# Bucket mixing of two head pairs at once, on two row tiles of 64 buckets

## The chip, the cores and the metric

The program runs on one Trainium2 chip, on all 8 of its cores, each with the same instructions and its own data. A core has a matrix engine (PE), a vector engine (DVE), a scalar engine (ACT), a general engine (POOL) and a queue engine (SP) that here only issues transfers. Each engine works through its own instructions in order; they meet at semaphores. The metric is the device time of the slowest core in microseconds (us), the median over runs.

## What is computed

The input is x (4 batches, 2048 tokens, 256 features), layer-normed. Added to x are an attention layer with 16 heads of 64 (4 look at neighbouring buckets, 12 are the sorted, Sinkhorn-like kind) and a mixture-of-experts layer with 64 experts and two shared ones. The part that this case is about is the 12 sorted heads, cut here to what matters:

```python
bq, bk, bv = ...                      # (heads, 64 buckets, 32 tokens, 64)
feats = concat([bq.sum(2), bk.sum(2)])            # one row a bucket
R = softmax(relu(einsum('bud,bdv->buv', feats, sort_w)))   # (64, 64) gate a head
bk_r = einsum('buv,bvtd->butd', R, bk)            # buckets mixed by the gate
bv_r = einsum('buv,bvtd->butd', R, bv)
dots = einsum('buie,buje->buij', bq, concat([bk_r, bk], axis=2)) * 64 ** -0.5
out  = einsum('buij,buje->buie', softmax(dots), concat([bv_r, bv], axis=2))
```

The experts' layer is, for each of 64 experts, `silu(x @ W1 + B1) @ W2 + B2` times the token's weight for that expert (zero outside its top 8), and the same without a weight for the shared experts.

## The kernel before

A core takes one batch and half of its tokens: 1024 tokens, 32 of the 64 buckets of 32 tokens. Since `R` mixes buckets and not features, the kernel mixes the normed input by the gate first and projects the mixed rows to keys and values after. All products but a few are done in about float32 by splitting each operand into a high part (rounded to fp32r) and the rest, with three products each (`passes`, L559 to L561).

The heads go in pairs p = 0 to 7; pairs 0 and 1 are the local ones, 2 to 7 the sorted ones. One list, `SCHEDULE`, sets the order of all work; each engine walks it and does its own part of every step. PSUM is 8 banks, taken in turn by the steps that need one, so PE can run at most 8 such steps ahead of the engines that empty the banks. In the loop over the sorted pairs one turn is a stage: the keys, values and queries of pair p (`kv`, `q`), the mixing of its rows (`mix`), the projection of the mixed rows (`sorted`), and in between what is left of pair p - 1 (softmax steps `max`, `exp`, `inv`, `mul`; `pt`, `pv`, `op`), and the gate of pair p + 1: `feat` (bucket sums times weights), `logit`, `gate` (a softmax on 32 rows by six short DVE instructions with one `exp` on ACT inside), `rt` (the gate turned on PE, copied by DVE). At the stage's end come the scores `s` and the turned values `v2` of pair p.

`mix` (L618 to L627): `rows_x` holds the normed rows with (bucket, half of its 32 tokens) on the 128 partitions, 16 tiles of 256 features. The gate `rt` stands with the same partitions, 128 columns of (2 heads, 2 halves, 32 own buckets), zero where the halves differ. A pair takes 4 groups (g) of 2 feature chunks (c) of 4 float32 products of 128 rows by 128 columns; each float32 product is two instructions of PE in the trace. ACT copies each of a pair's 8 banks to `mixed_h`, DVE subtracts to `mixed_l` (L1024), and the bank is free.

After the stages comes the experts' layer (FFN): 80 units, each a 128-wide block k of hidden features for 512 tokens t. PE computes `h` (6 products of 512 columns), ACT applies silu (L938), DVE scales by the experts' weights (L1187, from block 8 on), ACT rounds (`g`, L949), DVE subtracts (L1193), and PE adds the second product `y` (6 products) two units later (`LAG = 2`). For every second unit DVE also spreads the weights of the next block (`spread`, L1178), and ACT (L929) and POOL (L544) split the weights of a later block (`w`).

## Time and profile before

| | |
|---|---|
| median of 3 runs | 520.08 us (519.99 to 520.69) |
| the profiled execution's own time | 521.07 us |
| its span on the slowest core (core 1) | 519.5 us |
| spans of the 8 cores | 515.0 to 519.5 us |
| PE busy, share of the span | 500.2 us, 96% |
| DVE, ACT, POOL busy | 353.3, 283.6, 113.2 us |
| first stage (pair 2) begins | 69.07 us |
| FFN begins | 277.57 us |

A row of a table by stretches (windows) gives start and end, then length; then PE busy, PEld (its weight loads), DVE, ACT and POOL busy, each with its instructions (x); then PEclk, the DMA share and GB/s. A row of a timeline gives the start in us from the span's start, the length in us, the engine, the source line, the operation, what it writes and reads, the shape, and how many instructions are merged in it; in brackets the idle time before it and who ended it. Lengths of PE's instructions overlap, so the pace of PE is read from one start to the next. PEclk is the clock that PE was granted, 1.00 being 2.4 GHz and 0.50 being 1.2 GHz.

### The profile page before, as it was taken

To read this page: it belongs to the slowest core of one execution; us is meant where nothing else is said; L and a number is where in the kernel's file an instruction comes from. 1 tells how busy PE (TensorE), PEld (TensorE's weight loads), DVE (VectorE), ACT (ScalarE), POOL (GpSimd) and SP (SyncE) were. 2 spreads that over 40 slices of the span, in tenths; PEclk is the share of its full clock that TensorE was granted. 3 is DMA by queue.
4 is the path that set the end of the run, shared out by engine and by line. 5 is a ranking of instruction groups with operands and counts; after the bars stand their busy time and mean duration, and the time that the engine had idled before them with its cause. 6 is when DMAs were issued, how large, how long until landed. Compare 5 with 4: busy or idle time off the path is not lost.

```text
span 519.5 us, 10997 instructions; the slowest of 8 cores (515.0 to 519.5 us)
## 1 busy us (share of the span) xinstructions
PE 500.2 (96%) x3550; PEld 424.7 (82%) x3550; DVE 353.3 (68%) x648; ACT 283.6 (55%) x513; POOL 113.2 (22%) x103
## 2 busy tenths in 40 slices
PE   4799999999999999999999999999999999999995
PEld 4578888979999899899898888887777777777784
DVE  3367687886867868767575233577777777777774
ACT  2447556465574574655768646555554545454552
POOL 4064314022040030310114012211211221122100
PEclk9889999999999999999999999999999999999999
DMA  8623150101001001200002011121121111111002
GB/s 203 164 55 41 18 71 2 48 1 39 10 2 47 2 1 47 83 3 1 3 2 81 21 41 42 42 61 42 40 50 53 41 42 61 42 41 42 0 2 81
DMA packets 13111, 21.67 MB, mean 42 GB/s; under 512 B 2816, under 2 KB 6016, under 8 KB 13056
## 3 DMA queue, kind: packets, MB, share of 16 engines
q1 hardware_dynamic: 12480, 19.80, 14.8%
q10 hardware_dynamic: 576, 1.17, 0.8%
q8 instruction: 31, 0.51, 0.4%
q14 instruction: 24, 0.20, 0.1%
HBM read 17.82 MB, written 1.05 MB: 36 GB/s over the span
## 4 chain that ended last, share of the span: by engine, by line
PE 84%; DVE 8%; issue 3%; ACT 2%; DMA 1%; DVEq 0%; POOL 0%; ACTq 0%; POOLq 0%
PE ps L559 22%; PE ps L561 20%; PE ps L560 20%; PE ps L625 9%; PE ps L701 3%; PE ps L653 2%; PE ps L678 2%; PE ps L686 1%; DMA xb<-in_x 1%; DVE kv L1009 1%; DVE pr L1061 1%; DVE rsum L1070 1%; DVE rmax L1059 1%; PE ps L668 1%; DVE acc L1084 1%
## 5 line engine op out<-in xcount | busy, mean ns | idle before, releaser
L949 ACT ACTIVATE wh<-shared 128x512 fp32r<-128x512 f32 x80 | 50.6, 633 | 96.6 <-DVE shared L1187 87.2
L1193 DVE TENSOR_TENSOR wl<-shared,wh 128x512 fp32r<-128x512 f32 x80 | 54.7, 684 | 61.1 <-ACT wh L949 61.1
L544 POOL TENSOR_TENSOR mixed_l<-work,mixed_h 128x512 fp32r<-128x512 f32 x40 | 51.6, 1293 | 186.6 <-ACT mixed_h L929 186.6
L1187 DVE TENSOR_TENSOR shared<-shared 128x512 f32<-128x512 f32 x64 | 60.0, 937 | 15.4 <-ACT shared L938 15.0
L559 PE MATMUL ps<-wh,mixed_h 128*128 128x512 f32 x160 | 64.6, 404 | 1.4 <-DVE wl L1193 1.1
L559 PE MATMUL ps<-xh,mixed_h 128*128 128x512 f32 x160 | 62.8, 392 | 0.0
L561 PE MATMUL ps<-wh,mixed_l 128*128 128x512 f32 x160 | 62.5, 391 | 0.0
L560 PE MATMUL ps<-wl,mixed_h 128*128 128x512 f32 x160 | 62.4, 390 | 0.0
L561 PE MATMUL ps<-xh,mixed_l 128*128 128x512 f32 x160 | 62.3, 390 | 0.0
L560 PE MATMUL ps<-xl,mixed_h 128*128 128x512 f32 x160 | 62.3, 389 | 0.0
L938 ACT ACTIVATE shared<-ps,consts 128x512 f32<-128x512 f32 x80 | 53.9, 674 | 11.3 <-PE ps L561 10.8
L843 ACT ACTIVATE kv<-ps 64x256 f32<-64x256 f32 (+1 forms) x72 | 39.6, 620 | 37.5 <-PE ps L561 37.4
L539 POOL TENSOR_TENSOR pr<-pr,rinv 128x512 f32<-128x512 f32 x20 | 20.7, 1042 | 163.1 <-DVE rinv L1072 163.1
L1009 DVE COPY kv<-ps 64x256 f32<-64x256 f32 (+1 forms) x72 | 44.7, 641 | 15.7 <-ACT kv L843 9.4
L625 PE MATMUL ps<-rt,rows_x 128*128 128x128 f32 x384 | 52.2, 286 | 0.0
L625 PEld LDWEIGHTS ps<-rt,rows_x 128*128 128x128 f32 x384 | 47.7, 196 | 1.2
L1024 DVE TENSOR_TENSOR mixed_l<-ps,mixed_h 128x512 fp32r<-128x512 f32 x48 | 32.0, 685 | 23.2 <-ACT mixed_h L872 23.2
L559 PEld LDWEIGHTS ps<-wh,mixed_h 128*128 128x128 f32 x160 | 30.0, 187 | 17.6 <-issue 12.2
L1178 DVE STREAM_SHUFFLE shared<-cwq 128x1024 f32<-128x1024 f32 x32 | 42.2, 1319 | 0.0
L559 PE MATMUL ps<-xh,wh 128*128 128x512 f32 x96 | 40.8, 425 | 0.5 <-DVE xl L1000 0.5
L561 PE MATMUL ps<-xh,wl 128*128 128x512 f32 x96 | 38.8, 405 | 0.0
L560 PE MATMUL ps<-xl,wh 128*128 128x512 f32 x96 | 38.8, 405 | 0.0
(154 smaller groups left out, 977.1 us busy)
## 6 DMA issues: line engine op xcount, KB each, us to landing
work<-in_block_w SPq DMA_DIRECT2D x40, 256.0 KB, 2.6
wst<-in_pair_w SPq DMA_DIRECT2D x8, 512.0 KB, 4.2
others<-in_x SPq DMA_DIRECT2D x2, 512.0 KB, 12.9
rows_x<-shared SPq DMA_DIRECT2D x8, 128.0 KB
rows_x<-others SPq DMA_DIRECT2D x8, 128.0 KB
out<-acc SPq DMA_DIRECT2D x4, 256.0 KB, 2.6
consts<-in_consts ACTq DMA_DIRECT2D x1, 566.0 KB, 13.0
xb<-in_x ACTq DMA_DIRECT2D x2, 256.0 KB, 8.1
```

Of the source, the lines that this page charges most:

```text
L544: nc.gpsimd.tensor_tensor(ffn_l[:, k % SLOTS, :], stage[:, k % SLOTS, :], ffn_h[:, k % SLOTS, :].bitcast(F32), ALU.subtract).then_inc(bloc ...
L559: pe.matmul(outp, ah, bh, start=start, stop=False)
L560: pe.matmul(outp, ah, bl, start=False, stop=False)
L561: return pe.matmul(outp, al, bh, start=False, stop=stop)
L625: last = pe.matmul(psum("mix", p, g, c)[:, j * P:(j + 1) * P], rows_x[:, GROUP * g + j, c::DC], rt[:].rearrange("p s r u -> p (s r u)"), s ...
L843: last = nc.scalar.activation(to, src, ACT.Copy)
L938: nc.scalar.activation(hid[:, n % 2, :], psum("h", k, t), ACT.Silu, bias=bias[:, k:k + 1]).then_inc(*free_of(("h", k, t)))
L949: nc.scalar.activation(gh[:, n % 2, :], hid[:, n % 2, :], ACT.Copy).then_inc(g_hi, 1)
L1009: last = nc.vector.tensor_copy(to, src)
L1178: nc.vector.stream_shuffle(cwb[:, r % 2, :], cwq[:], [r] * (E // 2)).then_inc(cwb_ready, 1)
L1187: nc.vector.tensor_tensor(src, src, cwb[:, r % 2, t * FT:(t + 1) * FT], ALU.mult).then_inc(hid_scaled, 1)
L1193: nc.vector.tensor_tensor(gw[:, n % 2, :], hid[:, n % 2, :], gh[:, n % 2, :].bitcast(F32), ALU.subtract).then_inc(g_ready, 1)
```

## The change

Every even sorted pair p (2, 4, 6) now mixes for itself and for pair p + 1. `rows_x` has the token half r on partition block r (64 rows, all buckets) and `rt` holds the gates of both pairs, 128 columns of (2 pairs, 2 heads, 32 buckets) on each block of 64 partitions; the zeros are gone. For each feature chunk and each of 4 tiles PE does two products, one with rows 0 to 63 into one bank and one with rows 64 to 127 into the next. `mixed_h` and `mixed_l` have 2 + 4 slots in place of 2: the even pair's rows go to the first two in turn, the odd pair's into the four others, where they stay until the next stage projects them. So an even stage has 16 banks to mix and empty (4 groups x 2 chunks x 2 halves), an odd stage none.

The gates of two pairs are made in one odd stage (of pairs 4 and 5 in stage 3, 6 and 7 in stage 5); the gate of pair 3 is made around and in stage 2. The odd pair's weights for `feat` come by a transfer of their own (`load_features`). `rt` needs two turns in place of four.

In the FFN, `g` of a unit is put behind the `h` of the next unit, ahead of that step's `spread`.

What else moves: the accumulator `acc` gets x by an own 1 MB transfer; `xn` and `others` lie in the slots of `mixed_l`; `regroup` is two transfers a tile; the split of b2 is made in stage 7; SP takes its transfers from the schedule.

PE at the start of stage 4 (`kv`, `q` are ahead). Before, L686 turns probabilities (`pt`), L625 mixes, L701 is `pv`, L559 the first `sorted`:

```order
L686 MATMUL ps<-consts,pr 128x128 x4
L625 MATMUL ps<-rt,rows_x 128x128 x4
L686 MATMUL ps<-consts,pr 128x128 x4
L625 MATMUL ps<-rt,rows_x 128x128 x4
L701 MATMUL ps<-ptz,v 64x64 x16
L625 MATMUL ps<-rt,rows_x 128x128 x8
L559 MATMUL ps<-mixed_h,wh 128x256
```

PE at the same place after the change (L741, L678, L756, L606 are these steps):

```order
L741 MATMUL ps<-consts,pr 128x128 x4
L678 MATMUL ps<-rt,rows_x 128x2x64 x16
L741 MATMUL ps<-consts,pr 128x128 x4
L756 MATMUL ps<-ptz,v 64x64 x16
L678 MATMUL ps<-rt,rows_x 128x2x64 x16
L606 MATMUL ps<-mixed_h,wh 128x256
```

A group of 8 products became one of 16 of half the rows each; order counts a float32 product once.

DVE in stage 2, from the second softmax on. Before (L1009 copies keys and values out, L1116 the turned gate, L1059 and L1061 are `max`, L1070 and L1072 `inv`):

```order
L1009 COPY kv<-ps 64x16x32
L1116 COPY rt<-ps 128x128
L1059 TENSOR_REDUCE rmax<-ps 128x4
L1061 TENSOR_TENSOR pr<-ps,rmax 128x512
L1070 TENSOR_REDUCE rsum<-pr 128x4
L1072 RECIPROCAL rinv<-rsum 128x4
L1009 COPY kv<-ps 64x16x32
L1070 TENSOR_REDUCE rsum<-pr 128x4
```

After (L1070 is the copy of keys and values, L1184 of the turned gate, L1162 `logit`, L1127 and L1129 `max`, L1138 and L1140 `inv`, L1170 to L1179 `gate`):

```order
L1184 COPY rt<-ps 128x64
L1162 TENSOR_SCALAR gl<-ps 32x128
L1127 TENSOR_REDUCE rmax<-ps 128x4
L1129 TENSOR_TENSOR pr<-ps,rmax 128x512
L1138 TENSOR_REDUCE rsum<-pr 128x4
L1140 RECIPROCAL rinv<-rsum 128x4
L1070 COPY kv<-ps 64x16x32
L1170 TENSOR_REDUCE gmax<-gl 32x2
L1172 TENSOR_TENSOR gl<-gl,gmax 32x128
L1174 TENSOR_REDUCE gsum<-gl 32x2
L1176 RECIPROCAL ginv<-gsum 32x2
L1179 TENSOR_TENSOR gate<-gl,ginv 32x2x64 x2
```

The logits and the whole gate of pair 3 now stand between the second copy of keys and values and the third softmax sum. On PE the turn of that gate stands right behind the third `kv` of the stage.

DVE in the FFN before (L1187 scale, L1178 spread, L1193 the subtraction of `g`):

```order
L1187 TENSOR_TENSOR shared<-shared 128x512
L1178 STREAM_SHUFFLE shared<-cwq 128x1024
L1193 TENSOR_TENSOR wl<-shared,wh 128x512
L1187 TENSOR_TENSOR shared<-shared 128x512
L1193 TENSOR_TENSOR wl<-shared,wh 128x512
```

and after (L1255, L1246, L1261):

```order
L1255 TENSOR_TENSOR slots_l<-slots_l 128x512
L1261 TENSOR_TENSOR wl<-slots_l,wh 128x512
L1246 STREAM_SHUFFLE slots_l<-work 128x1024
L1255 TENSOR_TENSOR slots_l<-slots_l 128x512
L1261 TENSOR_TENSOR wl<-slots_l,wh 128x512
```

The subtraction that stands behind a scale is now that of the unit before, and the spread comes behind it.

The core of the diff:

```diff
           ("v2", 1, 2), ("s", 1, 2), ("v2", 1, 3), ("s", 1, 3)]
...
+        mix = [[("mix", p, g, c, r) for c in range(DC) for r in range(2)] for g in range(GROUPS)]
...
         if units == 4:
-            s += [m[0][0], m[1][0], m[0][1], m[2][0], m[1][1], m[0][2], m[0][3], ("kv", p, 0, 0), m[2][1], ("rt", p), m[3][0], m[1][2],
-                  m[1][3], ("kv", p, 0, 1), m[3][1], m[2][2], m[2][3], ("kv", p, 1, 0), m[3][2], m[3][3], ("kv", p, 1, 1), ("q", p, 0),
-                  ("mix", p, 0, 0), ("pt", prev, 0), ("mix", p, 0, 1), ("pt", prev, 1), ("mix", p, 1, 0), ("pt", prev, 2),
-                  ("pv", prev, 0), ("mix", p, 1, 1), ("pt", prev, 3), ("pv", prev, 1)]
+            s += [m[0][0], m[1][0], m[0][1], m[2][0], m[1][1], m[0][2], m[0][3], ("kv", p, 0, 0), ("rt", 2), ("logit", 3), ("lds", 4), m[2][1], m[3][0],
+                  m[1][2], m[1][3], ("kv", p, 0, 1), ("gate", 3), m[3][1], m[2][2], m[2][3], ("kv", p, 1, 0), m[3][2], m[3][3], ("rt", 3),
+                  ("kv", p, 1, 1), ("q", p, 0), *mix[0], ("pt", prev, 0), ("pt", prev, 1), *mix[1], ("pt", prev, 2),
+                  ("pv", prev, 0), ("pt", prev, 3), ("pv", prev, 1)]
+        elif p % 2 == 0:
+            s += [m[0][0], m[1][0], m[0][1], ("kv", p, 0, 0), m[0][2], m[0][3], m[1][1], ("kv", p, 0, 1), m[1][2], m[1][3],
+                  ("kv", p, 1, 0), ("kv", p, 1, 1), ("q", p, 0), ("pt", prev, 0), *mix[0], ("pt", prev, 1), ("pv", prev, 0), ("pv", prev, 1), *mix[1]]
+
+        if p % 2 == 0:
+            s += [("sorted", p, 0), ("pv", prev, 2), *mix[2], ("sorted", p, 1), ("pv", prev, 3), *mix[3],
+                  ("op", prev, 0), ("sorted", p, 2), ("op", prev, 1), ("op", prev, 2), ("sorted", p, 3), ("splitwo", p)]
         else:
-            s += [m[0][0], m[1][0], m[0][1], ("kv", p, 0, 0), m[0][2], m[0][3], m[1][1], ("kv", p, 0, 1), m[1][2], m[1][3],
-                  ("kv", p, 1, 0), ("kv", p, 1, 1), ("q", p, 0), ("pt", prev, 0), ("mix", p, 0, 0), ("pt", prev, 1), ("mix", p, 0, 1),
-                  ("pv", prev, 0), ("pv", prev, 1), ("mix", p, 1, 0), ("mix", p, 1, 1)]
-
-
-        first = [[("w", k) for k in range(SLOTS)[at:at + SLOTS // 2]] if p + 1 == PAIRS else [] for at in (0, SLOTS // 2)]
-        feat, logit, gate, rt = [[(name, p + 1)] if p + 1 < PAIRS else [] for name in ("feat", "logit", "gate", "rt")]
-        s += [("sorted", p, 0), ("pv", prev, 2), *feat,
-              ("mix", p, 2, 0), ("mix", p, 2, 1), *logit, ("sorted", p, 1), ("pv", prev, 3), *gate, ("mix", p, 3, 0), ("mix", p, 3, 1),
-              ("op", prev, 0), ("sorted", p, 2), *first[0], ("op", prev, 1), ("op", prev, 2), *rt, ("sorted", p, 3), ("splitwo", p)]
+            turns = {n: [("feat", n), ("logit", n), ("gate", n), ("rt", n)] for n in (p + 1, p + 2)} if p + 1 < PAIRS else {}
+            feat, logit, gate, rt = ([[turns[n][i]] for n in turns] or [[], []] for i in range(4))
+            more = [("lds", p + 2)] if turns else []
+            after = [("lds", p + 3)] if p + 3 < PAIRS else []
+            first = [[("w", k) for k in range(SLOTS)[at:at + SLOTS // 2]] if p + 1 == PAIRS else [] for at in (0, SLOTS // 2)]
+            s += [m[0][0], m[1][0], m[0][1], ("kv", p, 0, 0), *feat[0], m[0][2], m[0][3], m[1][1], ("kv", p, 0, 1), m[1][2], m[1][3],
+                  *logit[0], *more, ("kv", p, 1, 0), *gate[0], ("kv", p, 1, 1), ("q", p, 0), *rt[0], ("pt", prev, 0), ("sorted", p, 0), *feat[1],
+                  ("pt", prev, 1), *([("ldf", p + 4)] if p + 4 < PAIRS else []), ("pv", prev, 0), ("pv", prev, 1), ("sorted", p, 1), *logit[1], *after, *([("b2",)] if p + 1 == PAIRS else []),
+                  ("pv", prev, 2), ("pv", prev, 3), *gate[1], ("sorted", p, 2), *first[0], ("op", prev, 0), ("op", prev, 1), *rt[1],
+                  ("sorted", p, 3), ("op", prev, 2), ("splitwo", p)]
+        s += [("ldf", 5)] if p == 2 else []
+        s += [("ldp", p + 2)] if p + 2 < PAIRS else []
+        first = first if p + 1 == PAIRS else [[], []]
         s += [("splitw", p + 1)] if p + 1 < PAIRS else []
         s += {2: [("turnl", 1), ("choose",)], 3: [("weigh",)], 4: [("cwt", 0)], 5: [("cwt", 1)]}.get(p, [])
...
@@ -131,10 +142,13 @@
             k, t = order[n]
             r = k + 1 - SHARED_BLOCKS
             s.append(("h", k, t))
+            if n > 0:
+                s.append(("g", *order[n - 1]))
             if 0 <= r < ROUTED_BLOCKS and r not in spread:
                 spread.add(r)
                 s.append(("spread", r))
-            s.append(("g", k, t))
+        if n == UNITS:
+            s.append(("g", *order[n - 1]))
         if n >= LAG:
             k, t = order[n - LAG]
             s.append(("y", k, t))
...
+        after_r = beneath("after_r", [P, ROW_TILES * D], F32R)
         rows_x = sb("rows_x", [P, ROW_TILES, D])
-        mixed_h = sb("mixed_h", [P, 2, DC, BANK], F32R)
-        mixed_l = sb("mixed_l", [P, 2, DC, BANK], F32R)
+        slots_h = beneath("slots_h", [P, 2 + GROUPS, DC * BANK])
+        mixed_h = sb("mixed_h", [P, 2 + GROUPS, DC, BANK], F32R)
+        slots_l = beneath("slots_l", [P, 2 + GROUPS, DC * BANK])
+        mixed_l = sb("mixed_l", [P, 2 + GROUPS, DC, BANK], F32R)
...
+        def mixed_rows(x, g, c, r):
+
+            n = slice(g % 2, 3 + g, 2 + g - g % 2)
+            return x[:, n, c].rearrange("p a (y r u) -> p r a y u", r=2, u=OWN_B)[:, r]
+
+        def mix_bank(*step):
+
+            return psum(*step).rearrange("p (a y u) -> p a y u", a=2, u=OWN_B)
...
@@ -442,17 +480,25 @@
             def regroup(i):
 
                 wait_normed(sp, i)
-                rows = slice(i * HALVES_A_TILE, (i + 1) * HALVES_A_TILE)
-                sp.dma_start(rows_x[rows], normed_tile(i)).then_inc(rows_in, 16)
+                for r in range(2):
+                    at = r * BUCKETS + i * BUCKETS_A_TILE
+                    sp.dma_start(rows_x[at:at + BUCKETS_A_TILE], normed_tile(i)[half(r)]).then_inc(rows_in, 16)
...
+
+            def load_features(p):
+
+                if p > LOCAL_PAIRS + 1:
+                    wait_full(sp, "pv", LOCAL_PAIRS - 1, 3)
+                    wait_full(sp, "feat", p - 2)
+                sp.dma_start(feature_weights(p), a["pair_w"][p, :, 0:DC * QKV]).then_inc(featw_in, 16)
...
             load_sort(LOCAL_PAIRS)
+            sp.dma_start(acc[:], a["own"].rearrange("(n p) d -> p n d", p=P)).then_inc(own_in, 16)
             for i in range(OWN_TILES):
                 regroup(i)
             load_pair(2)
+            load_features(LOCAL_PAIRS + 1)
             for i in range(OWN_TILES, TILES):
                 regroup(i)
...
             def seed():
 
                 pool.wait_ge(consts_in, 16)
-                for k in range(OWN_PARTS):
-                    pool.wait_ge(x_in[k], 16)
-                nc.gpsimd.tensor_tensor(acc[:], xb[:, 0:OWN_TILES], bout.unsqueeze(1).to_broadcast([P, OWN_TILES, D]), ALU.add
+                pool.wait_ge(own_in, 16)
+                nc.gpsimd.tensor_tensor(acc[:], acc[:], bout.unsqueeze(1).to_broadcast([P, OWN_TILES, D]), ALU.add
...
-            def mix(p, g, c):
-
-                wait_free("mix", p, g, c)
+            def mix(p, g, c, r):
+
+                if r == 1:
+                    return
+                for r in range(2):
+                    wait_free("mix", p, g, c, r)
                 if (g, c) == (0, 0):
                     wait_evicted(pe, "rt", p)
-                    pe.wait_ge(rows_in, 16 * TILES)
+                    wait_evicted(pe, "rt", p + 1)
+                    pe.wait_ge(rows_in, 2 * 16 * TILES)
+                to = [psum("mix", p, g, c, r).rearrange("p (a t x) -> p t a x", a=2, t=GROUP) for r in range(2)]
                 for j in range(GROUP):
-                    last = pe.matmul(psum("mix", p, g, c)[:, j * P:(j + 1) * P], rows_x[:, GROUP * g + j, c::DC],
-                                     rt[:].rearrange("p s r u -> p (s r u)"), start=True, stop=True)
-                full(last, "mix", p, g, c)
+                    last = [pe.matmul(to[r][:, j], rows_x[half(r), GROUP * g + j, c::DC], rt[half(r)].rearrange("p a s u -> p (a s u)"),
+                                      start=True, stop=True) for r in range(2)]
+                for r in range(2):
+                    full(last[r], "mix", p, g, c, r)
 
             def sorted_kv(p, g):
 
                 wait_free("sorted", p, g)
 
-                wait_evicted(pe, "mix", p, g, DC - 1)
-                n = (nth["sorted", p, g] - 1) % 2
+                for r in range(2):
+                    wait_evicted(pe, "mix", p - p % 2, g, DC - 1, r)
+                n = 2 + g if p % 2 else g % 2
                 for h in range(2):
                     last = project(psum("sorted", p, g)[:, h * BANK // 2:(h + 1) * BANK // 2], p, 1 + h,
                                    *(lambda c, x=x: x[:, n, c].rearrange("p (t h x) -> p h t x", t=GROUP, h=2)[:, h]
...
-                        last = pe.transpose(psum("rt", p)[:, at:at + OWN_B], gate[:, s, h].rearrange("u v d -> u (v d)"),
-                                            ident[0:OWN_B, 0:OWN_B])
+                    last = pe.transpose(psum("rt", p)[:, s * OWN_B:(s + 1) * OWN_B], gate[:, s].rearrange("u r v -> u (r v)"),
+                                        ident[0:OWN_B, 0:OWN_B])
                 full(last, "rt", p)
...
+            def mix(p, g, c, r):
+
+                wait_full(act, "mix", p, g, c, r)
+                if g >= 2:
+                    wait_full(act, "sorted", p, g - 2)
+                elif p > LOCAL_PAIRS:
+                    wait_full(act, "sorted", p - 2, g + 2)
+                if p > LOCAL_PAIRS:
+                    wait_full(act, "sorted", p - 1, g)
+                nc.scalar.activation(mixed_rows(mixed_h, g, c, r), mix_bank("mix", p, g, c, r), ACT.Copy).then_inc(mixed_hi, 1)
...
+            def mix(p, g, c, r):
+
+                if (p, g, c, r) == (LOCAL_PAIRS, 0, 0, 0):
+                    dve.wait_ge(rows_in, 2 * 16 * TILES)
+                dve.wait_ge(mixed_hi, nth["mix", p, g, c, r])
+                to, hi = (mixed_rows(x, g, c, r) for x in (mixed_l, mixed_h))
+                nc.vector.tensor_tensor(to, mix_bank("mix", p, g, c, r), hi.bitcast(F32), ALU.subtract
+                                        ).then_inc(*free_of(("mix", p, g, c, r)))
```

## Rows read from the trace of the kernel before

**Rows 1.** The page's part 4: the chain that ended last, by engine.

```profile
PE 84%; DVE 8%; issue 3%; ACT 2%; DMA 1%; DVEq 0%; POOL 0%; ACTq 0%; POOLq 0%
```

**Rows 2.** Busy time by stretch: pairs 2, 3, 4, 7, then the FFN.

```profile
69.07:106.33 37.26, 36.41 (x368) 32.76 (x366) 29.85 (x79) 19.74 (x40) 7.85 (x8) 1.00 0.14 31
106.33:141.71 35.38, 34.78 (x351) 30.89 (x349) 27.60 (x54) 20.51 (x42) 5.74 (x6) 1.00 0.06 18
141.71:176.32 34.61, 34.61 (x355) 31.57 (x354) 25.84 (x50) 20.21 (x41) 5.74 (x6) 1.00 0.06 19
245.12:277.57 32.45, 32.45 (x327) 29.88 (x325) 21.60 (x37) 22.22 (x44) 8.23 (x8) 1.00 0.07 20
277.57:519.50 241.93, 235.50 (x1083) 186.82 (x1081) 158.44 (x226) 126.16 (x213) 48.60 (x38) 1.00 0.14 42
```

**Rows 3.** PE's timeline in the stage of pair 3: start, length, instructions.

```profile
117.38 1.15 PE L701 MATMUL ps<-ptz,v 128*64 128x64 f32 x32
118.47 2.15 PE L625 MATMUL ps<-rt,rows_x 128*128 128x128 f32 x16
120.37 0.36 PE L559 MATMUL ps<-mixed_h,wh 128*128 128x256 f32 x1
```

**Rows 4.** Weight loads of the mixing and of the scores: ns min/median/max.

```profile
L625 PEld LDWEIGHTS ps<-rt,rows_x x384: 194/196/197, 76.4 to 266.1; 128*128 128x128 f32 x192
...
L678 PEld LDWEIGHTS ps<-kv,qz x384: 132/138/138, 102.3 to 276.1; 128*64 128x64 f32 x192
```

**Rows 5.** DVE by line, stage of pair 4: busy, mean ns, idle before.

```profile
L1024 DVE TENSOR_TENSOR mixed_l<-ps,mixed_h 128x512 fp32r<-128x512 f32 x8 | 5.3, 684 | 4.1 <-ACT mixed_h L872 4.1
```

**Rows 6.** PE's timeline, stage of pair 2.

```profile
69.07 0.47 PE L559 MATMUL ps<-xh,wh 128*128 128x512 f32 x1
...
81.75 0.69 PE L701 MATMUL ps<-xb,v 128*64 128x64 f32 x16 [0.85 <-DVE kv L1009]
```

**Rows 7.** DVE's timeline, stage of pair 2.

```profile
77.25 0.69 DVE L1009 COPY kv<-ps 64x512 f32<-64x512 f32 x1
...
90.84 0.27 DVE L1094 TENSOR_SCALAR gl<-ps 32x128 f32<-32x128 f32 x1
...
94.06 0.26 DVE L1102 TENSOR_REDUCE gmax<-gl 32x2 f32<-32x128 f32 x1
...
95.84 0.48 DVE L1111 TENSOR_TENSOR gate<-gl,ginv 32x128 f32<-32x128 f32 x2
```

**Rows 8.** DVE's timeline: first keys' copy in stages 3 and 4.

```profile
111.08 0.69 DVE L1009 COPY kv<-ps 64x512 f32<-64x512 f32 x1 [0.33 <-DVE pr L1061]
...
144.94 0.69 DVE L1009 COPY kv<-ps 64x512 f32<-64x512 f32 x1 [0.33 <-DVE pr L1061]
```

**Rows 9.** Start of the program: a wait on PE, then stretches with the clock.

```profile
24.25 1.10 PE L579 MATMUL ps<-consts,shared 128*128 128x128 f32 x4 [3.09 <-ACT shared L830]
...
23.00:26.00 3.00, 1.75 (x6) 1.59 (x7) 0.48 (x2) 2.23 (x4) 0.00 (x0) 0.52 0.34 92
...
30.00:32.00 2.00, 2.00 (x12) 1.66 (x11) 0.96 (x5) 0.83 (x2) 2.00 (x3) 1.00 0.03 8
```

**Rows 10.** PE's timeline in the FFN, unit without a wait.

```profile
349.60 0.39 PE L560 MATMUL ps<-xl,mixed_h 128*128 128x512 f32 x1
...
350.96 0.39 PE L560 MATMUL ps<-wl,mixed_h 128*128 128x512 f32 x1
```

**Rows 11.** FFN later: DVE, PE and ACT around one exposed wait.

```profile
358.79 1.23 DVE L1187 TENSOR_TENSOR shared<-shared 128x512 f32<-128x512 f32 x1 [0.47 <-ACT shared L938]
...
361.18 0.66 DVE L1193 TENSOR_TENSOR wl<-shared,wh 128x512 fp32r<-128x512 f32 x1
...
364.49 1.24 DVE L1187 TENSOR_TENSOR shared<-shared 128x512 f32<-128x512 f32 x1 [0.47 <-ACT shared L938]
...
361.99 0.47 PE L559 MATMUL ps<-wh,mixed_h 128*128 128x512 f32 x1
...
363.65 0.67 ACT L938 ACTIVATE shared<-ps,consts 128x512 f32<-128x512 f32 x1
```

108 lines of the change are left out of this document (58 added, 50 removed), and 1 row of the table s.

## The prediction

> **What bounds the kernel now.** I read the chain of waits first, then busy time by stretches, then the rows of the engine that it names. The chain is 84% PE [rows 1]. By stretches, PE is busy 36.41 of 37.26 us in the stage of pair 2, 34.78 of 35.38 in that of pair 3, all of the stages of pairs 4 and 7, and 235.50 of 241.93 in the FFN, at full granted clock. DVE is next with 29.85, 27.60, 25.84 and 21.60 us in the four stages [rows 2]. So an edit that takes PE's time shortens the run until DVE, or a chain that alternates between engines, comes late, and an edit that takes only DVE's or ACT's time pays only where PE waits: 0.85, 0.60 and 6.43 us.
>
> **The mixing (part a).** In the stage of pair 3, sixteen mixing instructions take from 118.47 to 120.37, so 0.119 us each [rows 3]. The six sorted pairs have 384 of them [rows 4]: 384 x 0.119 = 45.7 us. After the change there are still 384 (3 stages x 4 groups x 2 chunks x 4 tiles x 2 halves x 2 instructions), still with 128 columns on both sides, but each uses 64 of PE's rows, and neighbours use different rows. No row of this trace shows two row tiles. The nearest show two column tiles: the products of `pv` with 64 columns, 32 instructions from 117.38 to 118.47 or 0.034 us each [rows 3]. By the mixing's rate, 64 columns one at a time would cost half of 0.119, 0.060 us; so two tiles ran side by side at 0.57 of the single pace. The gain lies between 0 (no overlap) and 22.8 (full); the measured factor 0.57 would give 19.6. I take 22.8, since the fixed part of an instruction weighs half as much on 128 columns as on 64: **-22.8**. It falls in the odd stages: an even stage keeps its 128 x 0.060 = 7.6 us, an odd one loses 7.6.
>
> The weight loads are where this can break. A mixing load lasts 196 ns, one of 64 columns 138 [rows 4], both longer than the pace of their products, so loads already overlap other work. The Trainium skill, "TensorE: Matmul & The Clock Gate", LDWEIGHTS (loading the stationary operand), says that a load's time goes by its columns and not by the contraction rows, at columns / 1.2 ns. By it a load with half the rows costs as much as before, and if the two row tiles' loads took turns, nothing of the 22.8 would come. The Trainium skill's "TensorEngine Tiling (Array Packing)", Key Properties, says that different tiles load and multiply in parallel; the 0.034 us above, shorter than the 53 ns that the first rule gives for 64 columns, agrees with the second for column tiles. No row shows it for row tiles; it is rival A.
>
> **Turned gates (b).** Two turns for four, six pairs: 12 turns less at about 0.08 us, an estimate from the 0.119 of a wider product: **-0.9**.
>
> **Waits of before that go (c).** In the stages of pairs 2 and 3 PE is idle 0.85 and 0.60 us [rows 2], 0.85 of it before `pv`, ended by DVE's copy of keys and values [rows 6]. After the change `pv` comes later behind that copy, and DVE has had PE's wait at the turned gate to catch up; what is late next is that gate, part d. **-1.5** (0 to -1.5).
>
> **Stage of pair 2 (d).** `rt` of pair 3 now stands right behind the third `kv`. PE comes there after three `kv` of six 512-column products at 0.2275 us each (349.60 to 350.96 is six of them [rows 10]), 1.37 each, 4.1 in all, and some 1.5 us for the first turn, the logits and the partial sums: 69.07 [rows 6] + 5.6 = 74.7. The gate it needs is made on DVE behind the second copy of keys and values, which is at 77.25 + 0.69 [rows 7]; DVE is that far behind there because four local softmaxes fill its queue. Add 0.14 (the features' copy) and 0.27 (the logits' copy), both new ahead of it, and then the gate's chain, 94.06 to 95.84 + 0.48 = 2.26 us [rows 7], with ACT's `exp` inside it: 80.6. Queued behind the waiting turn on PE are the last `kv`, `q` and the whole mixing, so nothing covers the wait: **+5.9**. The bounds are 0 (were DVE to reach the copy as soon as PE has the bank) and 8 (if the two softmax maxima behind the logits slip by one copy and one chain more).
>
> **The clock (e).** At the program's start PE waits 3.09 us and starts again at 24.25; in 23 to 26 us the granted clock is 0.52, the 1.2 GHz level, and 1.00 again in 30 to 32 [rows 9]. A wait of 5.9 us is longer than that one. If the same follows, PE runs some 5 to 7 us at half speed, and loses half of it: **+2.8** (0 to 3.7).
>
> **Odd stages (f).** In the stage of pair 3 the first copy of keys and values stands at 111.08, 4.75 us after the stage's start (106.33 [rows 2]), in that of pair 4 at 144.94, 3.23 after [rows 8]: the softmaxes of the pair before fill DVE first. After the change the features' copy of the next gate is queued behind this copy, and PE's `logit` needs it 3.3 us into the stage (two `kv` of 1.37 and the features' product, about 0.55). So PE waits till 4.75 + 0.69 + 0.3 = 5.7: 2.5 us in the stage of pair 3, and 3.23 + 0.69 + 0.3 - 3.3, about 1.0, in that of pair 5. The turn behind `q` then waits for logits, one more 0.69 copy and the 2.26 chain: two `kv` and `q` (4.1) cover most, 1.05 and 1.65 us stay. Pair 7 has no gates to make. **+6.1** (0 to 10; the second gate of each stage stands among `pv` and `sorted` with more room, and I cost it at nothing: its cover is three steps of 64-column and 256-column products).
>
> **Even stages (g).** DVE gets 8 more subtractions at 0.684 us, 5.5 us, and loses the gate, about 3 us; ACT has 8 more copies. In the stage of pair 4 that makes 28.4 busy of PE's 33.6, so DVE stays under PE on the mean. Before, it stood idle 4.1 us waiting for ACT's high parts [rows 5]. The 16 banks come in bursts of four in 1.9 us while DVE needs 2.7 for four, so it ends each stage about one bank late: `s` waits for the last sorted copy, some 0.5 each: **+1.6** for three stages (-1 to +10, see C).
>
> **FFN (h).** A unit without a wait has its products 0.2275 us apart, so two units of 12 take 5.46. Later two scales of DVE are 358.79 and 364.49, 5.70 us apart [rows 11]: 0.24 lost every two units. The chain around it: silu on ACT 363.65 plus 0.84 to the scale, the scale 1.24 (with POOL at work beside it), the spread, the subtraction ending at 361.84, and PE's `y` at 361.99, 0.15 behind [rows 11]. From about 356 to 507 that makes 26.5 times 0.24 = 6.4, which is also the idle time that the stretch has, 241.93 - 235.50 [rows 2]. After the change the subtraction that stands behind a scale belongs to the unit before, whose rounded part is long there, and the spread no longer stands in front of it. By the same lengths `y` is then ready when PE gets there, with a slack of 0 to 0.2 us. The last unit's subtraction gets nothing to hide behind, and `y` of the first is 0.4 late: +0.9. **-5.5** (-6.4 to +6: with no slack the wait moves a unit on).
>
> **Moved at no cost:** SP's transfers, the 1 MB `acc`, the b2 split and the slots shared with `xn`. DMA's share is 0.06 to 0.14 in these stages [rows 2], and the weights are asked for a stage ahead. Should one be late, PE waits one transfer, 1 to 3 us.
>
> **Sum:** -22.8 - 0.9 - 1.5 + 5.9 + 2.8 + 6.1 + 1.6 - 5.5 = -14.3. From the profiled execution, 521.07 us, that is 506.8; the median of before is 0.99 lower than that execution, so **505.8**.
>
> **Rivals.** A, the row tiles don't run side by side, as loads of 128 columns take turns: part a is 0, and g too, since PE is slower. -14.3 + 22.8 - 1.6 = +6.9: 527.0, slower. For it: a load lasts 196 ns against a pace of 119 [rows 4]. Against it: the column tiles [rows 3]. It decides from an overlap under 30% (6.9 of 22.8), and is slower than before only because of the waits d to f. Chance 0.12. B, the gates' waits are half or less, since the new order lets DVE come to its copies earlier than in the rows of before (in the odd stages it has no mixed rows to subtract), and the clock holds: 2.9 + 2.8 + 3.0 less than the sum, about 497. Against it stands that DVE's place at 77.25 is set by its queue. Chance 0.14. C, DVE sets the even stages: if its 8.8 us of idle there (34.61 - 25.84 [rows 2]) stay, the stage is 28.4 + 8.8 = 37.2 in place of 33.6, three times 3.5, less the 1.6 I have: +8.9, about 515. For it speaks that each bank passes from ACT to DVE in turn, and that DVE idled 4.1 us for ACT there [rows 5]. The Trainium skill, "TensorEngine Tiling (Array Packing)", PSUM Bottleneck, says that tiling speeds TensorE but not the emptying of PSUM, which is this rival. An FFN whose subtraction comes a unit late ends at the same place. Chance 0.16. My forecast, 500 to 512 by itself, has 0.58.
>
> **How the numbers follow.** The range 492 to 519 takes in B and C and leaves out most of A. What a measurement of this kernel can tell from no change is about 0.2%, 1.0 us. Slower is A, 0.12, less a little for its own spread, and a little from C with d to f at their upper ends: 0.12. Same 0.03, faster 0.85.
>
> **What would show it.** Right: mixing instructions about 0.060 us apart; odd stages about 31 (pair 3), 30 (pair 5) and 25 (pair 7) long, even ones 33 to 34; in the stage of pair 2 one wait of PE of about 5.9 us ended by DVE's gate, a stage of 42 to 46 us, and PEclk under 1.00 behind it; in the FFN all products 0.228 apart. Wrong: 0.119 between mixing instructions (A); no wait ahead of the turn (B); PE waiting for mixed rows or a bank in each even stage (C); a wait before `y` in each unit.

## The result, and the profile after

The changed kernel takes 515.09 us (median of 4 runs, 512.73 to 516.12) against 520.04 us before: a ratio of 0.990 with a 95% interval of 0.986 to 0.993. It is faster, by 5 us or 1.0%; 14.3 us were forecast, and 515.1 lies inside the range of 492 to 519. Run again later beside other kernels it took 513.33 us (ratio 0.985, 0.983 to 0.988), so a gain of 2 us over it by one of the kernels below is in doubt. One run each of two experiments below, 551.0 us of odd_late and 552.7 us of busy_wait, fell in a slower state of the chip with a low granted clock on one die; the ratios leave them out, and without them the two medians are 509.42 and 510.00 us.

The profiled execution took 515.37 us. Its slowest core (core 7) has a span of 513.8 us, the others 505.0 to 510.5. Before, the cores lay between 515.0 and 519.5. So the mean core gained 8.7 us (517.3 to 508.6) and the slowest, which is the metric, 5.7: the change also spread the cores.

The engines' totals and the chain of waits of the page after (busy us, share, instructions; then shares of the span):

```profile
PE 480.2 (93%) x3538; PEld 404.7 (79%) x3538; DVE 339.6 (66%) x647; ACT 284.6 (55%) x513; POOL 113.8 (22%) x103
...
PE 82%; DVE 5%; issue 4%; DMA 3%; ACT 3%; SPq 1%; DVEq 0%; ACTq 0%
```

The chain is still PE's, 82% [rows 1]. PE is busy 20 us less than before (500.2), and the span is only 5.7 us shorter. So some 14 us of idle PE are new, and part of the busy time may be slow. The busy time by stretches of core 7 shows where (stages of pairs 2, 3, 4, 5 and 7, then the FFN; columns as in [rows 2]):

```profile
69.75:116.16 46.41, 40.41 (x411) 34.64 (x410) 34.06 (x85) 23.78 (x48) 7.83 (x8) 0.89 0.11 32
116.16:153.17 37.01, 31.32 (x308) 26.71 (x306) 26.50 (x54) 16.82 (x35) 5.80 (x6) 0.91 0.10 30
153.17:187.08 33.91, 33.91 (x396) 30.57 (x393) 28.51 (x50) 23.69 (x48) 5.75 (x6) 1.00 0.06 17
187.08:217.81 30.73, 28.75 (x312) 24.52 (x309) 22.70 (x50) 16.39 (x34) 5.97 (x6) 1.00 0.08 21
251.31:276.20 24.89, 24.54 (x264) 22.10 (x261) 16.94 (x31) 17.73 (x36) 8.22 (x8) 1.00 0.09 24
276.20:513.80 237.60, 230.77 (x1083) 186.87 (x1080) 143.48 (x226) 128.45 (x213) 48.88 (x38) 1.00 0.14 43
```

Against [rows 2], stage by stage, with my sum split in the same way:

| stretch | before | after, core 7 | change | forecast | after, all cores |
|---|---|---|---|---|---|
| to the stage of pair 2 | 69.07 | 69.75 | +0.7 | 0 | 67.4 to 69.9 |
| pair 2 | 37.26 | 46.41 | +9.2 | +8.1 | 42.8 to 46.4 |
| pair 3 | 35.38 | 37.01 | +1.6 | -5.0 | 32.2 to 37.0 |
| pair 4 | 34.61 | 33.91 | -0.7 | +0.5 | 33.9 |
| pair 5 | 34.60 | 30.73 | -3.9 | -5.3 | 30.7 |
| pair 6 | 34.20 | 33.50 | -0.7 | +0.5 | 33.5 |
| pair 7 | 32.45 | 24.89 | -7.6 | -7.6 | 24.9 |
| FFN and end | 241.93 | 237.60 | -4.3 | -5.5 | |

The forecast adds up to -14.3, core 7 to -5.7. The start of the stage of pair 2 lay between 64.9 and 69.1 us on the eight cores before (66.9 on the mean) and is 68.5 on the mean now (68.1 in a later run of the same kernel). Whether the change set that later start, which the forecast had at nothing, no run shows. The stages of pairs 4 to 7 are alike on every core within 0.05 us. Only those of pairs 2 and 3 differ from core to core, and they hold 7.7 of the 8.6 us missed. PEclk says how: 0.89 and 0.91 there, where before it was 1.00. The mixing itself does nearly what the forecast said: counted from each of its instructions' start to the next start on PE, so with all borders, it takes 25.4 us in all, against 47.6 before. In the stage of pair 4, 32 instructions take from 160.61 to 162.70 with a turn of probabilities right behind: 0.065 us with that border, 0.0605 from start to start inside, against 0.119 [rows 3]:

```profile
160.61 2.15 PE L678 MATMUL ps<-rt,rows_x 64*128 64x128 f32 x32
162.70 0.55 PE L741 MATMUL ps<-consts,pr 128*128 128x128 f32 x3
```

In the FFN, DVE's scale is back at 0.69 us, since POOL's split no longer lies beside it, and two units take 5.45 us (400.74 to 406.19) where it was 5.70 [rows 11]:

```profile
400.74 0.69 DVE L1255 TENSOR_TENSOR slots_l<-slots_l 128x512 f32<-128x512 f32 x1 [1.43 <-ACT slots_l L999]
...
406.19 0.69 DVE L1255 TENSOR_TENSOR slots_l<-slots_l 128x512 f32<-128x512 f32 x1 [1.44 <-ACT slots_l L999]
```

The waits of PE on that core (who waited, for whom: total us, times, longest):

```profile
PE ps L802 <- DVE gate L1179: 7.5, 5, 3.1
...
PE ps L794 <- DMA sw<-in_sort: 4.0, 1, 4.0
...
PE ps L794 <- DVE feat L1156: 1.2, 1, 1.2
```

L802 is the turned gate, L794 the logits. The first and third kind were forecast. The second, 4.0 us for the transfer of pair 3's sort weights, was not, nor was one of 0.8 us some 3 us into the stage of pair 3, for a bank that a softmax maximum on DVE still held. The timeline of PE at the start of the stage of pair 2 shows both and what follows on each:

```profile
71.32 0.31 PE L802 MATMUL ps<-consts,gate 32*128 32x32 f32 x2
75.58 1.03 PE L794 MATMUL ps<-sw,feat 128*32 128x128 f32 x4 [3.96 <-DMA sw<-in_sort]
76.55 0.80 PE L606 MATMUL ps<-xh,wh 128*128 128x512 f32 x1
77.14 0.63 PE L607 MATMUL ps<-xl,wh 128*128 128x512 f32 x1
77.56 0.63 PE L608 MATMUL ps<-xh,wl 128*128 128x512 f32 x1
...
80.51 0.40 PE L606 MATMUL ps<-xh,wh 128*128 128x512 f32 x1
80.74 0.39 PE L607 MATMUL ps<-xl,wh 128*128 128x512 f32 x1
...
83.41 0.28 PE L802 MATMUL ps<-consts,gate 32*128 32x32 f32 x2 [2.04 <-DVE gate L1179]
...
84.47 0.63 PE L608 MATMUL ps<-xh,wl 128*128 128x512 f32 x1
84.90 0.63 PE L606 MATMUL ps<-xh,wh 128*128 128x512 f32 x1
```

77.14 to 77.56 is 0.42 from one 512-column product to the next, 80.51 to 80.74 is 0.23, and 84.47 to 84.90 is 0.43 again. PE waits, comes back at half speed, recovers, waits and is slow again. The windows of 3 us around these places give the granted clock (last but two of the columns):

```profile
69.00:72.00 3.00, 2.62 (x17) 1.98 (x15) 2.53 (x4) 2.24 (x4) 0.00 (x0) 1.00 0.66 151
75.00:78.00 3.00, 2.42 (x8) 1.72 (x9) 1.17 (x3) 0.00 (x0) 0.00 (x0) 0.50 0.04 14
81.00:84.00 3.00, 0.96 (x5) 0.52 (x4) 2.08 (x8) 1.30 (x3) 0.00 (x0) 0.97 0.00 0
84.00:87.00 3.00, 3.00 (x8) 2.34 (x7) 1.93 (x5) 0.52 (x1) 2.03 (x3) 0.50 0.00 0
129.00:132.00 3.00, 1.94 (x16) 1.93 (x17) 1.83 (x4) 0.90 (x2) 0.57 (x1) 0.94 0.00 0
132.00:135.00 3.00, 3.00 (x28) 2.38 (x29) 1.42 (x3) 1.32 (x3) 0.00 (x0) 0.50 0.04 8
```

0.50 is the 1.2 GHz level. On core 7 it falls twice in the stage of pair 2 and once in that of pair 3, each time during a wait of PE or right behind it. Of the eight cores seven have a fall in the first of these stages (core 6 has none), four in the second (2, 4, 6 and 7). In the kernel before none has one in either.

On SP the missed wait is a matter of the queue. Its transfers (start, time to issue them, target and source, count):

```profile
60.53 4.87 SPq L485 DMA_DIRECT2D rows_x<-slots_l  x8
65.56 1.24 SPq L509 DMA_DIRECT2D sw<-in_sort  x2
66.96 0.44 SPq L494 DMA_DIRECT2D wst<-in_pair_w  x1
```

Eight transfers of normed rows take 4.87 us to issue, twice as many as in the kernel before, and pair 3's sort weights (L509) stand behind them. They were free to go when logit 2 had been read at 58.5. Their second half is issued at 66.2 and lands 9.2 us later, where issued ahead of the eight (sort_early, below) it lands after 3.4. PE needs them at 71.6 and gets them at 75.6.

### The profile page after: what moved, and what is told of

It reads as the page before. It is cut to its first block, busy times and chain, and to the rows that moved or that the text cites. A ratio compares the mean times of both kernels' runs of the same rounds, so it can differ in the third digit from the quotient of the medians.

```text
span 513.8 us, 11045 instructions; the slowest of 8 cores (505.0 to 513.8 us)
## 1 busy us (share of the span) xinstructions
PE 480.2 (93%) x3538; PEld 404.7 (79%) x3538; DVE 339.6 (66%) x647; ACT 284.6 (55%) x513; POOL 113.8 (22%) x103
## 3 DMA queue, kind: packets, MB, share of 16 engines
HBM read 20.04 MB, written 1.05 MB: 41 GB/s over the span
## 4 chain that ended last, share of the span: by engine, by line
PE 82%; DVE 5%; issue 4%; DMA 3%; ACT 3%; SPq 1%; DVEq 0%; ACTq 0%
PE ps L606 22%; PE ps L608 21%; PE ps L607 21%; PE ps L678 5%; PE ps L756 3%; PE ps L708 2%; PE ps L733 2%; PE ps L741 2%; DMA sw<-in_sort 2%; DMA xb<-in_x 1%; SPq L485 1%; PE ps L723 1%; PE ps L794 1%; DVE stats L1039 1%; ACT kv L902 1%
## 5 line engine op out<-in xcount | busy, mean ns | idle before, releaser
L999 ACT ACTIVATE slots_l<-ps,consts 128x512 f32<-128x512 f32 x80 | 55.0, 688 | 93.8 <-PE ps L608 92.9
L591 POOL TENSOR_TENSOR mixed_l<-rows_x,mixed_h 128x512 fp32r<-128x512 f32 x40 | 51.9, 1300 | 171.8 <-ACT mixed_h L990 171.8
L1255 DVE TENSOR_TENSOR slots_l<-slots_l 128x512 f32<-128x512 f32 x64 | 44.5, 696 | 54.8 <-ACT slots_l L999 54.8
L1261 DVE TENSOR_TENSOR wl<-slots_l,wh 128x512 fp32r<-128x512 f32 x80 | 54.8, 685 | 30.0 <-ACT wh L1010 29.9
L606 PE MATMUL ps<-wh,mixed_h 128*128 128x512 f32 x160 | 63.1, 394 | 2.0 <-DVE wl L1261 1.9
L606 PE MATMUL ps<-xh,mixed_h 128*128 128x512 f32 x160 | 62.8, 392 | 0.0
L1070 DVE COPY kv<-ps 64x256 f32<-64x256 f32 (+1 forms) x72 | 44.3, 639 | 19.4 <-ACT kv L902 9.5
L1010 ACT ACTIVATE wh<-slots_l 128x512 fp32r<-128x512 f32 x80 | 49.7, 622 | 0.0
L606 PE MATMUL ps<-xh,wh 128*128 128x512 f32 x96 | 42.2, 440 | 1.2 <-DVEq L1133 0.8
L1246 DVE STREAM_SHUFFLE slots_l<-work 128x1024 f32<-128x1024 f32 x32 | 42.0, 1311 | 0.0
L606 PEld LDWEIGHTS ps<-wh,mixed_h 128*128 128x128 f32 x160 | 29.9, 187 | 14.4 <-issue 4.2
L1086 DVE TENSOR_TENSOR mixed_l<-ps,mixed_h 128x512 fp32r<-128x512 f32 x48 | 29.9, 682 | 9.1 <-ACT mixed_h L933 9.0
L608 PEld LDWEIGHTS ps<-wh,mixed_l 128*128 128x128 f32 x160 | 30.0, 188 | 6.7
L608 PEld LDWEIGHTS ps<-xh,mixed_l 128*128 128x128 f32 x160 | 30.0, 188 | 6.4
```

The lines of the kernel that those rows point to most:

```text
L591: nc.gpsimd.tensor_tensor(ffn_l[:, k % SLOTS, :], stage[:, k % SLOTS, :], ffn_h[:, k % SLOTS, :].bitcast(F32), ALU.subtract).then_inc(bloc ...
L606: pe.matmul(outp, ah, bh, start=start, stop=False)
L608: return pe.matmul(outp, al, bh, start=False, stop=stop)
L999: nc.scalar.activation(hid[:, n % 2, :], psum("h", k, t), ACT.Silu, bias=bias[:, k:k + 1]).then_inc(*free_of(("h", k, t)))
L1010: nc.scalar.activation(gh[:, n % 2, :], hid[:, n % 2, :], ACT.Copy).then_inc(g_hi, 1)
L1070: last = nc.vector.tensor_copy(to, src)
```

## The experiments

All times are medians with ratios to the kernel before as run in the same series (520.04 to 520.53 us). "Stage" is a stage's length on PE.

### Where the halved mixing comes from

Both products of a step on one row tile:

```diff
-   last = [pe.matmul(to[r][:, j], rows_x[half(r), GROUP * g + j, c::DC], rt[half(r)]..., start=True, stop=True) for r in range(2)]
+   last = [pe.matmul(to[r][:, j], rows_x[half(0), GROUP * g + j, c::DC], rt[half(0)]..., start=True, stop=True) for r in range(2)]
```

> The changed kernel, but both products of a mixing step read rows 0 to 63 of rows_x and of the gate, so the tokens of the second half are mixed from the first half's rows: same count, shapes and banks, one row tile. If it is the two row tiles side by side that halve the time, the pace goes from 0.0605 back to about 0.119 us an instruction, an even stage gets 7.5 us longer and the whole about 22: 535 to 538. If a product of 64 rows is cheaper by itself, the pace stays 0.06: 515.

Measured: 534.03 us (one run), 1 us under what was expected. PE in an even stage, core 4:

```profile
170.05 4.03 PE L678 MATMUL ps<-rt,rows_x 64*128 64x128 f32 x32
174.01 0.38 PE L606 MATMUL ps<-mixed_h,wh 128*128 128x256 f32 x1
```

From 170.05 to 174.01, or 0.121 each from start to start inside the 32. The even stages are 41.2 and 40.8 us in place of 33.9 and 33.5. So a product of 64 rows is no cheaper than one of 128 ([rows 3]: 0.119); the two tiles side by side are the whole gain, 0.121 to 0.0605.

The same work with four products of one tile, then four of the other:

```diff
-   for j in range(GROUP):
-       last = [pe.matmul(to[r][:, j], rows_x[half(r), ...], rt[half(r)]...) for r in range(2)]
+   last = [None, None]
+   for r in range(2):
+       for j in range(GROUP):
+           last[r] = pe.matmul(to[r][:, j], rows_x[half(r), ...], rt[half(r)]...)
```

> The changed kernel with the mixing's loops exchanged: the four products of rows 0 to 63 first, then the four of rows 64 to 127; the result is the same. If two row tiles overlap only where neighbours in PE's queue use different tiles, most of the gain goes: about 0.105 us an instruction (only the borders between the groups of eight instructions overlap), 530 to 535. If PE takes later products ahead, 0.06 and 515.

Measured: 523.16 us (one run), stages of pairs 4 and 6 36.9 and 36.5 us. PE, core 2:

```profile
167.02 2.95 PE L680 MATMUL ps<-rt,rows_x 64*128 64x128 f32 x32
169.90 0.39 PE L606 MATMUL ps<-mixed_h,wh 128*128 128x256 f32 x1
```

From 167.02 to 169.90, 0.0862 from start to start inside the 32. Neither expectation was right. The order of the two tiles in the queue counts, but less than I had thought: a little over half of the gain stays ((0.121 - 0.0862) of (0.121 - 0.0605)).

### The FFN by itself

The kernel before with this edit alone:

```diff
             s.append(("h", k, t))
+            if n > 0:
+                s.append(("g", *order[n - 1]))
...
-            s.append(("g", k, t))
+        if n == UNITS:
+            s.append(("g", *order[n - 1]))
```

> The kernel before with only the FFN's order changed: g of a unit behind the h of the next. If the FFN's share of the change stands by itself, the stages keep their lengths (37.3, 35.4, 34.6, 34.6, 34.2, 32.5) and the stretch from the first h to the end goes from 237.5 to about 233.4 us, so about 516.0 in all, -4.1. The rival, that the FFN's gain in the changed kernel comes from what else moved there (weights staged in other memory, the transfers' order), expects 519 to 520.

Measured: 516.23 us, ratio 0.993 (0.990 to 0.995). All stages are as before within 0.05 us, and from the first `h` to PE's last product there are 232.8 to 233.5 us against 237.5; the changed kernel has 233.3 to 233.5. The FFN's 4.1 us stand by themselves. So the rest of the change, with the mixing's 22 us in it, brought the slowest core only 1 to 3 us (515.09 and 513.33 against 516.23).

### Pair 2: the transfer or the gate

```diff
-          ("lds", 3), ("ldp", 3), ("gate", 2), ...
+          ("ldp", 3), ("gate", 2), ...
             for i in range(OWN_TILES, TILES):
+                if i == TILES - 4:
+                    load_sort(LOCAL_PAIRS + 1)
                 regroup(i)
```

> The changed kernel, but the transfer of pair 3's sort weights is issued on SP ahead of the last 8 row transfers (right after logit 2) in place of behind them. Theory 1, DVE's queue sets the gate: PE's wait for the transfer (3 to 4 us) goes, the wait at the turn of gate 3 grows from 2.0 to about 5, the stage of pair 2 gets 1 to 3.5 us shorter (43 to 45 in place of 44 to 46.4 on the slow cores): about 512 to 514. Theory 2, the late transfer is the cause and both waits hang on it: both go, and the clock holds; stage 36 to 38, about 506.

Measured: 511.50 us, ratio 0.984 (0.981 to 0.986). The stage of pair 2 is 43.3 to 44.6 us on the eight cores. The wait for the transfer is gone on all of them; the one for the gate is 5.3 us on all (core 3):

```profile
79.21 0.39 PE L804 MATMUL ps<-consts,gate 32*128 32x32 f32 x2 [5.33 <-DVE gate L1181]
```

That is theory 1, and the forecast's own working: 5.9 us for a gate that DVE's queue sets. In the changed kernel the transfer's wait (2.9 to 4.0) and the gate's (1.4 to 3.2) stand in its place, 4.5 to 6.2 together; taking one away lengthens the other. The stage is 1.2 us shorter on the mean (45.2 to 44.0) and 1.8 on the longest: the clock now falls once on each core, and never twice. The median is 3.6 us under 515.09 and 1.8 under 513.33, the two times of the changed kernel, so this experiment shows what sets the gate and leaves the size of its gain open.

The other order, on top of this one:

```diff
-            s += [m[0][0], m[1][0], m[0][1], m[2][0], m[1][1], m[0][2], m[0][3], ("kv", p, 0, 0), ("rt", 2), ("logit", 3), ("lds", 4), m[2][1], m[3][0],
-                  m[1][2], m[1][3], ("kv", p, 0, 1), ("gate", 3), m[3][1], m[2][2], m[2][3], ("kv", p, 1, 0), m[3][2], m[3][3], ("rt", 3),
-                  ("kv", p, 1, 1), ("q", p, 0), *mix[0], ...
+            s += [m[0][0], m[1][0], ("rt", 2), m[0][1], ("logit", 3), m[1][1], m[2][0], ("kv", p, 0, 0), ("lds", 4), ("gate", 3),
+                  m[2][1], ("kv", p, 0, 1), ("kv", p, 1, 0), ("rt", 3), m[3][0], m[0][2], m[0][3], m[1][2], m[1][3], ("kv", p, 1, 1), m[3][1], ("q", p, 0),
+                  m[2][2], m[2][3], m[3][2], m[3][3], *mix[0], ...
```

> sort_early with another order in the stage of pair 2: turn of gate 2 and logit 3 ahead of the first kv, gate 3 on DVE behind the third softmax maximum and the first copy of keys and values, turn 3 on PE behind the third kv, most softmax sums behind it. Theory (DVE's queue sets the gate): the gate is done some 4 us earlier, PE's 5.33 us wait shrinks to about 1.5 and a second of up to 1 comes, and the clock holds on most cores: stage of pair 2 38 to 40 us in place of 43.3 to 44.7, about 506.5 in all. Rival: DVE has about 33 us of work in this stage, the sums that were put off now hold up pt and the mixed banks: stage not under 42, 510 or more.

Measured: 507.64 us, ratio 0.976 (0.973 to 0.979). The stages of pairs 1 and 2 together are 68.3 us on every core (71.5 to 75.1 in the changed kernel), so that of pair 2 is 39.6. PE's waits in it, core 1:

```profile
77.83 0.28 PE L804 MATMUL ps<-consts,gate 32*128 32x32 f32 x2 [1.22 <-DVE gate L1181]
81.03 0.47 PE L608 MATMUL ps<-xh,wh 128*128 128x512 f32 x1 [1.33 <-DVEq L1135]
```

1.22 us for the gate, and 1.33 for a bank that the put-off softmax maximum holds. The spread over the cores is gone with the long wait, and the clock is 1.00 on all eight in this stage.

### The clock

```diff
+KEEP = (12, 12, 6)
...
+            def keep(outp, n):
+                for _ in range(n):
+                    pe.matmul(outp[:, 0:P], ident, ident, start=True, stop=True)
...
+                if p == 3:
+                    keep(psum("logit", p), KEEP[0])
                 wait_evicted(pe, "feat", p)
                 pe.wait_ge(sw_in, 32 * (p - LOCAL_PAIRS + 1))
...
+                if p in (3, 4):
+                    keep(psum("rt", p), KEEP[p - 2])
                 pe.wait_ge(gate_step, GATE_STEPS * nth["gate", p])
```

> The changed kernel; on PE 12 products of the identity with itself (about 2.9 us) ahead of the wait for pair 3's sort weights, 12 ahead of that for gate 3 and 6 (1.4 us) ahead of that for gate 4, into the bank that the step behind overwrites. They do no useful work and fill waits that are there anyway. Theory: the waits' second cost is the clock, which falls behind an idle PE. The granted clock stays 1.00 in the stages of pairs 2 and 3, the first gets 42 to 43 us (now 42.8 to 46.4), the second 32 to 34 (now 32.2 to 37): about 510. Rival: the clock falls for another reason (the load of the whole chip, a fixed period) and does so all the same: 514 to 516.

Measured: 510.07 us, ratio 0.980 (0.978 to 0.982), with more instructions on PE and nothing else changed. The stage of pair 2 is 42.7 to 43.7 us. The clock in the windows of the same place, core 4:

```profile
72.00:75.00 3.00, 2.45 (x15) 1.87 (x15) 1.55 (x5) 0.00 (x0) 0.81 (x1) 1.00 0.07 25
75.00:78.00 3.00, 3.00 (x21) 2.71 (x20) 2.47 (x6) 0.60 (x1) 1.03 (x1) 1.00 0.10 22
81.00:84.00 3.00, 3.00 (x24) 2.34 (x24) 2.24 (x5) 1.25 (x3) 2.29 (x3) 1.00 0.00 0
84.00:87.00 3.00, 3.00 (x44) 2.71 (x42) 1.75 (x3) 2.98 (x7) 2.73 (x3) 1.00 0.03 8
```

In the stage of pair 2 it is 1.00 throughout on all eight cores. The stage of pair 3 is 32.2 us on five cores. On cores 0, 4 and 5, with 35.6, a wait of 1.83 us is still left behind the six products, and the clock falls behind it. So the fallen clock follows from PE's being idle, and a wait can cost PE more than its length. In the changed kernel the two falls in the stage of pair 2 take about 4 us of core 7's 9.2: the nine products from 76.55 to 80.51 take 1.9 us more than at 0.2275, the logits ahead of them 0.4, and the nine from 83.65 to 87.37 1.7. By core, the stage less its waits is 36.6 us on core 6, where the clock held, and 2.7 to 4.2 more on the seven others: 3.1 on the mean of the eight.

### Pair 3: why the cores differ

In the changed kernel the turn of gate 4 waits 1.3 us on three of the cores and 3.1 on the others. DVE and POOL of core 7 (long) in the stage of pair 3; L1172 and L1179 are in the gate's chain, L569 and L567 are POOL's split of weights:

```profile
126.08 0.85 DVE L1172 TENSOR_TENSOR gl<-gl,gmax 32x128 f32<-32x128 f32 x1
...
128.07 1.84 DVE L1179 TENSOR_TENSOR gate<-gl,ginv 32x128 f32<-32x128 f32 x2
```

```profile
126.06 0.74 POOL L569 TENSOR_TENSOR wl<-wst,wh 128x256 fp32r<-128x256 f32 x1
...
127.77 1.80 POOL L569 TENSOR_TENSOR wl<-wst,wh 128x768 fp32r<-128x768 f32 x1
```

and of core 0 (short):

```profile
122.27 0.28 DVE L1172 TENSOR_TENSOR gl<-gl,gmax 32x128 f32<-32x128 f32 x1
...
123.69 0.57 DVE L1179 TENSOR_TENSOR gate<-gl,ginv 32x128 f32<-32x128 f32 x2
```

```profile
122.27 0.89 POOL L569 TENSOR_TENSOR wl<-wst,wh 128x256 fp32r<-128x256 f32 x1
...
124.07 1.90 POOL L569 TENSOR_TENSOR wl<-wst,wh 128x768 fp32r<-128x768 f32 x1
```

The same subtraction takes 0.28 or 0.85 us, the same two products 0.57 or 1.84. The products are long where POOL's subtraction had begun 0.3 us before (127.77 against 128.07) and short where DVE was first (123.69 against 124.07), and then POOL's is longer (1.90 against 1.80). Of the 1.84 us the first product has 1.64 and the second 0.27: the first ends 0.14 us behind POOL's subtraction (127.77 + 1.80), and so does the long subtraction of DVE behind POOL's (126.06 + 0.74). So DVE's instruction stood still until POOL's was through. At the subtraction the two engines start together, by the trace 3 or 4 ns apart on the three short cores and 6 to 23 ns on the five long ones: a race decides which is let through, and with it whether the core's stage is short or long. In the profile of after_again (below) seven cores are short and one is long. The Trainium skill, "SBUF — State Buffer", Who interferes with whom, has this as a rule: a VectorE instruction with two SBUF inputs contends with a GpSimd instruction that reads SBUF, over a port pair that is an exclusive lock, and which of the two is issued first decides who blocks. The trace agrees where it can tell the order: 1.84 us for the products where POOL was first, 0.57 where DVE was; at the subtraction, 0.85 or 0.28, the starts are too close to tell.

```diff
             def splitw(p):
...
+                if p in SINKS[2::2]:
+                    pool.wait_ge(gate_step, GATE_STEPS * nth["gate", p])
                 split_columns(p, slice(0, DC * QKV), w_hi, w_split)
```

> The changed kernel, but POOL splits the weights of pairs 4 and 6 only when the gate of that pair is made on DVE. Theory: in the stage of pair 3 POOL's subtraction, which reads and writes SBUF, holds up DVE's gate product (1.84 us in place of 0.57) on the cores with a stage of 34 to 37 us, PE waits 3.1 in place of 1.3 us for it and its clock then falls. Then every core has a stage of pair 3 of about 32.2 us, and the slowest core gets 3 to 5 us faster: about 510 to 512. Rival: the long wait comes from something else in these cores, and POOL's work only happens to lie there: the spread of 32 to 37 us stays, 514 to 515.

Measured: 510.56 us, ratio 0.981 (0.979 to 0.984). The long form of the gate's products is gone: they take 0.28 us each on all eight cores, and the stage of pair 3 is 32.1 to 32.7 us on six cores and 34.2 on two. The turn's wait is 1.22 us on core 6 and 1.81 on the seven others:

```profile
123.43 0.28 PE L804 MATMUL ps<-consts,gate 32*128 32x32 f32 x2 [1.81 <-DVE gate L1181]
```

The 0.6 us between them is the gate's first subtraction, still 0.87 on those seven: POOL's split of the output weights (the smaller, 256 columns) had not been held back. Behind 1.8 us of waiting the clock still fell on cores 1 and 7, which are the two with 34.2. Against the changed kernel's two times the median is 4.5 or 2.8 us lower, with the wait for the gate 1.3 us shorter on the cores that had the long form.

```diff
-                  *logit[0], *more, ("kv", p, 1, 0), *gate[0], ("kv", p, 1, 1), ("q", p, 0), *rt[0], ("pt", prev, 0), ("sorted", p, 0), *feat[1],
...
+                  ("kv", p, 1, 0), ("kv", p, 1, 1), ("q", p, 0), *feat[0], ("pt", prev, 0), ("sorted", p, 0), *logit[0], *more, ("pt", prev, 1), *feat[1],
+                  *gate[0], *([("ldf", p + 4)] if p + 4 < PAIRS else []), ("pv", prev, 0), ("pv", prev, 1), ("sorted", p, 1), ...
+                  ("pv", prev, 2), *rt[0], ("pv", prev, 3), ("sorted", p, 2), *logit[1], *after, *first[0], ("op", prev, 0), *gate[1], ("op", prev, 1),
+                  ("sorted", p, 3), *rt[1], ("op", prev, 2), ("splitwo", p)]
```

> The changed kernel, but in the stages of pairs 3 and 5 the features, logits, gates and turns stand further back (first features behind q, first turn behind the second sorted, second turn at the end). Theory: PE's waits there (0.8, 1.2, 1.3 to 3.1 and 0.5 us; 1.3 and 0.5) are a matter of order alone, go, and with them the fallen clock: stage of pair 3 28.5 to 30 on every core, of pair 5 about 29; about 506 to 508. Rival: DVE is behind in these stages whatever the order, and the waits come back at the mixed rows' places (sorted) or at the turned gate later: less than 2 us of gain on the cores that now have 32.2, 510 to 512.

Measured: 509.62 us, ratio 0.980 (0.977 to 0.982). The stage of pair 3 is 30.3 us on six cores and 31.8 on two, that of pair 5 30.0 or 31.6, the longer ones with a fallen clock. Of the waits ahead of the first turn 0.24 us is left, but one of 1.53 us came up at the second turn, which now stood too near behind its gate:

```profile
134.93 0.28 PE L802 MATMUL ps<-consts,gate 32*128 32x32 f32 x2 [1.53 <-DVE gate L1179]
```

So it was order, as the theory said, but this order did not remove all of it, and the time stayed above the 506 to 508 expected.

### All of it together

two_early and odd_late in one kernel, with the second turn behind the second half of `q`; the same with POOL's split held back as in pool_late; and the changed kernel as it is:

```diff
-                  ("sorted", p, 3), *rt[1], ("op", prev, 2), ("splitwo", p)]
+                  ("sorted", p, 3), ("op", prev, 2), ("splitwo", p)]
...
-        s += [("q", p, 1), *first[1], ...
+        late = rt[1] if p % 2 else []
+        s += [("q", p, 1), *late, *first[1], ...
```

> two_early and odd_late together, with the second turn of an odd stage moved back once more, behind the second half of q. Theory: PE's waits of the stages of pairs 3 and 5 are gone altogether (28.7 to 29 and 28.5 us), that of pair 2 is 39.6 as in two_early, nothing new waits: 499 to 501. Rival: DVE's queue gives the waits back in the even stages, where it now finds more work: 504 to 507.

> best, and POOL's split of the weights of pairs 4 and 6 held back behind the first gate of the stage, as in pool_late. Theory: where PE has cover for the gate, POOL's hold on DVE costs nothing, so the same time as best within 0.7 us. Rival: the contention still shows, best_pool is 1 to 3 us faster; or the later split holds up the first kv of the next stage: 1 to 3 us slower.

> The changed kernel once more, for the comparison on the same chip: 513 to 516 as before, with stages of pair 3 between 32.2 and 37 us by core.

Measured: 497.93 us (ratio 0.957, 0.955 to 0.959), 1 us under what was expected, 496.97 us (0.955, 0.953 to 0.957) and 513.33 us. The stages of pairs 3 and 5 are 28.7 and 28.3 us on every core, those of pairs 4, 6 and 7 as in the changed kernel. Core 6 of the first, stages of pairs 3, 4 and 5 (the first column is start and end):

```profile
109.44:138.10 28.66, 28.26 (x307) 24.07 (x306) 23.78 (x53) 16.68 (x35) 5.75 (x6) 1.00 0.14 39
138.10:172.02 33.92, 33.92 (x395) 30.50 (x393) 29.38 (x51) 23.54 (x48) 5.75 (x6) 1.00 0.06 17
172.02:200.36 28.34, 28.34 (x311) 24.59 (x310) 21.38 (x49) 16.52 (x34) 5.75 (x6) 1.00 0.06 23
```

PE is idle for 0.4 us in the three, at a clock of 1.00, and on no core does the clock fall in the stages of pairs 2 and 3. The spans of the eight cores lie between 493.4 and 496.3 us. With the split held back the stage of pair 3 is another 0.4 us shorter on every core; the difference of the medians is 1.0 us and their intervals overlap, so whether it is faster stays open. Against the changed kernel in the same series (513.33) the two are 15.4 and 16.4 us faster, against the one before 22.6 and 23.6. The gate's first subtraction still takes 0.82 to 0.88 us on all cores of the first: there PE has other work, and the hold of POOL on DVE costs next to nothing.

## Why the prediction was wrong, step by step

- The mixing (a), -22.8: right: 0.0605 us an instruction inside a group, so 384 x (0.119 - 0.0605) = 22.5, and 22.2 with the borders (47.6 to 25.4). The stage of pair 7, which has neither a gate nor a mixing, got 7.6 us shorter, as forecast. Taking the full gain and not the 0.57 of the column tiles was right; the reason given, that a fixed part of an instruction weighs half as much on 128 columns, no run tests. The load of a row tile takes 193 ns against 196 for 128 rows [rows 4], so the loads did not get shorter, and yet the products ran at twice the pace: that two tiles' loads would take turns (rival A) did not happen. The Trainium skill, "TensorE: Matmul & The Clock Gate", LDWEIGHTS (loading the stationary operand), has a load go by its columns and not by the contraction rows; 193 against 196 ns agrees with that. Its figure, columns / 1.2 ns, gives 107 ns for 128 columns and 53 for 64, where this trace has 196 and 138, and these decide.
- Turned gates (b), -0.9: right in kind. They took 2.2 us before and 1.5 to 1.6 now, so -0.6.
- Pair 2 (d), +5.9: right in size and in what sets it, which is DVE's queue (5.3 us where only the gate was late). One wait was missed, for a transfer on SP behind eight others. I had costed SP's moved transfers at 1 to 3 us at most and not in the sum, without laying the new order of SP beside the time at which PE needs each. It cost next to nothing because the gate would have held PE anyway: the two waits together are 5.5 us on the mean of the cores. That was luck.
- The clock (e), +2.8: the mechanism was right. In the stage of pair 2 it is 3.1 on the mean of the cores but nothing on one and about 4 on core 7, where the wait came in two parts and the clock fell with each. It also had to stand in the stage of pair 3, where I had none.
- Odd stages (f), +6.1: this is the step that failed. The stage of pair 3 was to be 5.0 us shorter and was 1.6 longer on the slowest core, 6.6 of the 8.6 us missed. On the cores with the short form the waits are 0.8, 1.2, 1.3 and 0.5 us, 3.8 against my 3.55. The sum agrees better than its parts: the wait for the logits is 1.2 and not 2.5, that at the first turn 1.3 and not 1.05, and the 0.8 for a bank and the 0.5 at the second turn I had at nothing. The stage got 3.2 us shorter there and not 5.0, for the most part because it now makes two gates: the feature, logit and turned-gate products of a second pair, some 1.4 us, which I had left in the even stages; their -0.7 in place of +0.5 is the other side of it. On the five cores with the long form DVE stood still behind POOL (+1.8, 1.3 of it taken away in pool_late), and the clock fell with the longer wait on four of them (some +1.4 on two, +2.5 and +3.0 on two, core 7 among them; nothing on core 5). I had taken the duration of the gate's chain from a place where nothing stopped it, and moved it to one at which POOL splits weights.
- Even stages (g), +1.6, and rival C: DVE keeps up, and C did not come. The +0.5 each was for a wait of `s` on DVE's last sorted copy; there is none, as PE is busy in all of the 33.91 us of the stage of pair 4. With the 1.4 us that moved away added back, the even stages are nevertheless some 0.7 longer than before, 0.5 of it in the mixing: 8.5 us in such a stage, with its borders, where each stage took 8.0 before. So the size was near and the cause another: luck.
- Waits of before (c): gone as forecast.
- FFN (h), -5.5: right in mechanism, -4.3 in size, -4.1 by itself. Two units take 5.46 us from about 356 on, as forecast. One number was read wrongly on the way: I said that the 6.4 us of idle time of that stretch were the exposed waits. They are not; 4.4 of them lie behind PE's last product, and 2 at the FFN's first and last steps. The 0.24 us a period shows only in the starts of the products; their modelled ends cover it. The agreement of the two 6.4 was chance. Counted from starts more than 0.26 us apart, the stretch from 10 us into the FFN to 500 us had 6.6 us of exposed waits in 56 places before and 1.3 in 12 now: 5.3 gained and not 6.4, as a few small ones stay. The two new waits are as forecast: the first `y` 0.82 in place of 0.44, the last 1.08 in place of 0.71.
- The metric: I summed on one core. The time is that of the slowest of eight, and where a wait is on the edge of a clock fall the eight no longer agree: 505.0 to 513.8 us. Against a mean gain of 8.7 the slowest core's is 5.7. So of the 8.6 us missed on the slowest core 3.0 come from the spread alone.

## What to carry to other kernels

Work that is moved takes the neighbours of its new place: lay its duration beside what another engine that reads the same memory does at that time, and the queue of every engine that issues for it, before using a duration from the old place. Where PE would wait, give it cover from independent products, as the wait can cost more than its length once the clock falls: putting other work in front of these waits gave 15 us here, where the change had given 5 to 7. And where a program runs on several cores, a term that may fall either way is to be counted at its bad end, since the slowest core counts.

## What the runs showed of the hardware

- Two fp32 products of 64 rows on different row tiles run side by side, 0.0605 us an instruction against 0.121 on one tile, with loads of 193 ns each. With four products of one tile ahead of four of the other it is 0.0862.
- A DVE instruction with two operands in SBUF took 1.64 us in place of 0.28 behind a POOL subtraction that had begun 0.3 us earlier, and ended 0.14 us after it. Where the two began within some 20 ns of each other, which one was held up differed from core to core of the same run.
- A transfer of pair 3's sort weights landed 9.2 us after its issue behind eight transfers of 64 KB on the same queue, and 3.4 us after it when it was issued ahead of them.
- PE's granted clock fell to 0.50 with ten of the twelve waits of 3 us and more in the stages of pairs 2 and 3 of the changed kernel, and with some of 1.5 to 1.8 us, but not on every core: core 6 waited 2.99 and 3.21 us in the stage of pair 2 and core 5 3.17 us in that of pair 3, and both kept it. What decides between two cores with the same wait stays open. Where the wait was filled with products (busy_wait, stage of pair 2), none of the eight fell.
